# Squares of odd groups on VectorE in the first stage, and the second own variance behind the stage

**Trace summary.** How to read it: one execution, slowest core, us unless ns; L and a number is a source line. 1 busy time by engine, 2 the same in 40 slices (tenths; PEclk the granted TensorE clock), 3 DMA queues, 4 the chain that set the end, 5 groups by cost and what they waited for, 6 DMA issues and landing times.

```text
span 343.2 us, 8978 instructions; the slowest of 8 cores (338.6 to 343.2 us)
## 1 busy us (share of the span) xinstructions
PE 290.8 (85%) x3772; PEld 178.0 (52%) x3772; DVE 214.4 (62%) x503; ACT 188.5 (55%) x361; POOL 43.7 (13%) x66
## 2 busy tenths in 40 slices
PE   2787679899999997787679789969887997999996
PEld 1242136666766666424566545545445655565563
DVE  1246837888888886546499637744556667645452
ACT  1399775777766772157345234558566473534441
POOL 8001200000000000060020001112320311211211
PEclk9999789999999999789658559999999998999999
DMA  6999100000000000000000000000000000010000
GB/s 150 285 268 184 27 0 7 4 4 4 4 4 4 5 5 4 0 2 0 0 1 0 2 0 1 2 0 0 3 1 2 1 2 0 0 25 0 0 14 13
DMA packets 4377, 8.81 MB, mean 26 GB/s; under 512 B 2512, under 2 KB 3152, under 8 KB 4208
## 3 DMA queue, kind: packets, MB, share of 16 engines
q1 hardware_dynamic: 4336, 8.23, 10.1%
HBM read 7.82 MB, written 0.40 MB: 24 GB/s over the span
## 4 chain that ended last, share of the span: by engine, by line
PE 61%; DVE 18%; ACT 8%; issue 7%; DMA 3%; POOL 1%; SPq 0%; DVEq 0%; ACTq 0%
PE P L1128 10%; PE P L776 7%; PE P L720 6%; PE P L763 4%; PE P L1153 4%; PE P L714 4%; PE P L1150 4%; PE P L993 3%; DMA x1f<-in_patches 3%; PE P L1045 3%; DVE dz_rows L1583 3%; PE P L1032 3%; DVE dsum L1546 2%; PE P L877 2%; DVE masked L1727 2%
## 5 line engine op out<-in xcount | busy, mean ns | idle before, releaser
L1452 ACT ACTIVATE su<-P 128x448 f32<-128x448 f32 (+3 forms) x48 | 23.8, 498 | 37.1 <-PE P L1128 34.8
L1128 PE MATMUL P<-xm,wmh 128*128 128x448 f32 (+3 forms) x96 | 36.1, 378 | 3.6 <-ACT su L1452 1.8
L1399 ACT ACTIVATE pt<-P 112x672 f32<-112x672 f32 (+3 forms) x44 | 26.1, 642 | 19.6 <-PE P L1032 19.2
L1844 DVE TENSOR_TENSOR hh<-su,P 128x448 f32<-128x448 f32 (+3 forms) x48 | 26.4, 561 | 11.7 <-ACT su L1452 10.1
L1128 PE MATMUL P<-xm,wml 128*128 128x448 f32 (+3 forms) x96 | 33.1, 347 | 0.0
L993 PE MATMUL P<-kx,qx 128*112 128x336 f32 (+4 forms) x80 | 28.4, 434 | 3.8 <-DVE mx L1727 2.3
L1727 DVE CUSTOM_DVE_ANT_0 masked<-P,con 112x336 f32<-112x336 f32 (+5 forms) x56 | 24.8, 469 | 7.1 <-PE P L993 6.9
L1206 ACT ACTIVATE si<-P,fraw 128x512 f32<-128x512 f32 (+1 forms) x26 | 17.4, 669 | 21.6 <-PE P L714 21.5
L776 PEld LDWEIGHTS P<-dz_rows,xs_rows 64*64 64x64 f32 x784 | 21.3, 133 | 10.4 <-DVE dz_rows L1583 10.4
L1128 PEld LDWEIGHTS P<-xm,wmh 128*128 128x128 f32 (+1 forms) x96 | 18.1, 188 | 16.3 <-issue 9.8
L776 PE MATMUL P<-dz_rows,xs_rows 64*64 64x128 f32 x784 | 24.4, 272 | 1.0 <-DVE dz_rows L1583 1.0
(11 more groups left out here) (232 smaller groups left out, 647.7 us busy)
## 6 DMA issues: line engine op xcount, KB each, us to landing
x1f<-in_patches SPq DMA_DIRECT2D x2, 768.0 KB, 12.5
mraw<-in_w SPq DMA_DIRECT2D x2, 724.0 KB, 19.8
con<-in_con SPq DMA_DIRECT2D x1, 991.0 KB, 16.5
x1f<-in_patches SPq DMA_DIRECT2D x1, 832.0 KB, 14.6
rope<-in_rope SPq DMA_DIRECT2D x1, 588.0 KB, 16.9
x1f<-in_patches SPq DMA_DIRECT2D x1, 512.0 KB, 10.2
own<-in_own SPq DMA_DIRECT2D x1, 392.0 KB, 10.7
w<-in_w SPq DMA_DIRECT2D x1, 384.0 KB, 20.8
```

Source lines behind the costliest of these rows:

```text
L1128: last = mm(P[0:m, b + n % 2, 0:width(c)], w[:, o:o + m], xm[j][:, tok_cols(c)], start=(w is wmh), stop=(w is wml))
L1399: nc.scalar.activation(pt[0:TP, kb % 2, 2 * hp:2 * hp + 2, q0:q1], P[0:TP, b:b + 2, unread:unread + q1 - q0], ACT.Exp, scale=float(HD) ** ...
L1452: nc.scalar.activation(su[0:r, n % 2, 0:w], P[0:r, 2 + n % 2, 0:w], ACT.Silu).then_inc(S["silu_done"], 1)
L1844: V.tensor_tensor(hh[0:r, g % 2, m % 3, 0:w], su[0:r, m % 2, 0:w], P[0:r, 4 + m % 2, 0:w], ALU.mult).then_inc(S["hh_ready"], 1)
```

**Old kernel.**

| | before |
|---|---|
| time, median of 3 runs | 345.26 us (343.85 to 345.73) |
| profiled execution: its own time; span of its slowest core | 344.99 us; 343.2 us |
| busy, share of the span: PE, DVE, ACT, POOL | 85%, 62%, 55%, 13% |
| first squares on ScalarE start | 11.80 us |
| last normalised write (128 columns) ends | 40.51 us |
| first silu of the second stage starts | 42.81 us |
| four 512-column matmuls of a group on TensorE: at 21.49 us; at 39.47 us, after 1.73 us idle | 1.08 us; 1.97 us |

**Task.**

```python
h = patches @ W + b                                  # 16 x 784 tokens of 64 features
h = h + recall(layernorm(h))                         # a two-layer residual net: one AdamW step on it
                                                     # from the gradient over ALL tokens, then applied
h = h + ffn(layernorm(h))                            # attention and 8 experts, top 2

def _layernorm(x, axis=-1, eps=1e-05):
    m = jnp.mean(x, axis=axis, keepdims=True)
    v = jnp.var(x, axis=axis, keepdims=True)
    return (x - m) / jnp.sqrt(v + eps)
```

**Patch.** The squares of odd groups move from ScalarE to VectorE. VectorE first writes centred tokens plus bias to SBUF (in a buffer that the second stage uses later), squares that copy, and uses the same copy for the group's normalised write. It does so for group g+1 at the head of its step for even g. ScalarE makes the squares of even group g+2 between the logarithm and the exponential of group g. The first own variance stays ahead of the write of group 7; the second moves behind the last group's write. The casts to `sel` and `selp` move from the start of the second stage into its group 1.

```diff
--- before.py
+++ after.py
@@ -348,7 +348,8 @@
             "weights_split": "DVE: low part of weight block n (SPLIT)",
 
             "hc_ps": "PE: centred tokens of group g",
-            "hsq_ready": "ACT: their squares",
+            "hsq_ready": "ACT: their squares, of an even group",
+            "hsq_odd": "DVE: the same, of an odd group",
             "var_ps": "PE: variance of each token, on every feature's row",
             "log_ready": "ACT: ln(variance + eps)",
             "rs1_ready": "ACT: 1 / standard deviation",
@@ -733,7 +734,7 @@
             def variances(g):
 
 
-                pe.wait_ge(S["hsq_ready"], g + 1)
+                pe.wait_ge(S["hsq_odd" if g % 2 else "hsq_ready"], g // 2 + 1)
 
                 if OWN_FROM + 2 <= g < OWN_FROM + 2 + OWN:
                     pe.wait_ge(S["own_saved"], g - OWN_FROM - 1)
@@ -1234,13 +1235,13 @@
             squares(0)
             for g in range(GROUPS):
                 w = GROUP_W[g]
-                if g + 1 < GROUPS:
-                    squares(g + 1)
                 act.wait_ge(S["var_ps"], g + 1)
                 if g >= 2:
 
                     act.wait_ge(S["x1f_ready"], g - 1)
                 curve(logv[g % 2], 4 + g % 4, ACT.Ln, eps_ln[:], 1.0, w).then_inc(S["log_ready"], 1)
+                if g % 2 == 0 and g + 2 < GROUPS:
+                    squares(g + 2)
                 act.wait_ge(S["log_ready"], g + 1)
                 nc.scalar.activation(rs1[g % 2][:, 0:w], logv[g % 2][:, 0:w], ACT.Exp, scale=-0.5).then_inc(S["rs1_ready"], 1)
                 if OWN_FROM <= g < OWN_FROM + OWN:
@@ -1519,24 +1520,41 @@
                 V.scalar_tensor_tensor(low, raw, lnw[:, ln:ln + 1], high.bitcast(F32), ALU.mult,
                                        ALU.subtract).then_inc(S["weights_split"], 1)
 
+            def own_variance(i):
+
+                dve.wait_ge(S["own_saved"], i + 1)
+                variance(h_of[i], True, S["own_var"], link, st[i], own_sq[i][:], own_mid[i][:])
+
+            def with_bias(g):
+
+                return (error, dsum)[g // 2 % 2][:, 0:GROUP_W[g]]
+
+            def squares(g):
+
+                w = GROUP_W[g]
+                if g >= 4:
+                    dve.wait_ge(S["x1f_ready"], g - 3)
+                dve.wait_ge(S["hc_ps"], g + 1)
+                link(V.tensor_scalar(with_bias(g), P[:, g % 4, 0:w], bias_tok[:], None, ALU.add))
+                V.tensor_tensor(hsq[1][:, 0:w], with_bias(g), with_bias(g), ALU.mult).then_inc(S["hsq_odd"], 1)
+
             for g in range(GROUPS):
-
-                if g in OWN_AT:
-                    i = OWN_AT.index(g)
-                    dve.wait_ge(S["own_saved"], i + 1)
-                    variance(h_of[i], True, S["own_var"], link, st[i], own_sq[i][:], own_mid[i][:])
+                w = GROUP_W[g]
+                if g % 2 == 0 and g + 1 < GROUPS:
+                    squares(g + 1)
+                if g == OWN_AT:
+                    own_variance(0)
                 dve.wait_ge(S["rs1_ready"], g + 1)
-                V.scalar_tensor_tensor(x1f[:, cols_of(g)], P[:, g % 4, 0:GROUP_W[g]], bias_tok[:],
-                                       rs1[g % 2][:, 0:GROUP_W[g]], ALU.add, ALU.mult).then_inc(S["x1f_ready"], 1)
+                if g % 2:
+                    ins = V.tensor_tensor(x1f[:, cols_of(g)], with_bias(g), rs1[1][:, 0:w], ALU.mult)
+                else:
+                    ins = V.scalar_tensor_tensor(x1f[:, cols_of(g)], P[:, g % 4, 0:w], bias_tok[:], rs1[0][:, 0:w], ALU.add, ALU.mult)
+                ins.then_inc(S["x1f_ready"], 1)
+            own_variance(1)
             for i in range(OWN):
 
                 dve.wait_ge(S["own_rstd"], i + 1)
                 V.tensor_tensor(x1_of[i], own_mid[i][:], over_tiles(st[i][:, 3, :]), ALU.mult).then_inc(S["own_ready"], 1)
-
-            dve.wait_ge(S["later_loaded"], 16 * len(LATER_LOADS))
-            dve.wait_ge(S["set_done"], 1)
-            V.tensor_copy(sel[:], con[:, C_SELH:C_SELH + 768].rearrange("p (o r) -> p o r", o=6))
-            V.tensor_copy(selp[:], con[0:40, C_PAIR:C_PAIR + PAIRS * 128].rearrange("p (o r) -> p o r", o=PAIRS))
 
             def before_first(g):
 
@@ -1608,6 +1626,10 @@
                 if g == 0:
                     dve.wait_ge(S["xt_ps"], 2)
                     V.tensor_copy(xt[:, tok_cols(1)], P[:, XT_BANK + 1, 0:width(1)]).then_inc(S["xt_saved"], 1)
+                if g == 1:
+                    dve.wait_ge(S["later_loaded"], 16 * len(LATER_LOADS))
+                    V.tensor_copy(sel[:], con[:, C_SELH:C_SELH + 768].rearrange("p (o r) -> p o r", o=6))
+                    V.tensor_copy(selp[:], con[0:40, C_PAIR:C_PAIR + PAIRS * 128].rearrange("p (o r) -> p o r", o=PAIRS))
                 if 2 <= g <= len(SPLIT) + 1:
                     low_part(g - 2)
             before_first(GROUPS - 1)
@@ -1871,7 +1893,7 @@
 
 LOAD_FROM = [0, 1, 3, 6, 9, GROUPS]
 PATCH_LOADS = len(LOAD_FROM) - 1
-OWN_AT = (7, 10)
+OWN_AT = 7
 
 MEMORY_TURN = "omm" + "ppppqppq" + "xxxxq" * 4 + "x" * 6 + "d"
 SCORE_TURN = "u" + "x" * 6 + "s" + "sxx" * 18 + "ssst"
```

**Outcome.** The kernel now needs 2.4% more time.

The changed kernel took 353.87 us (median of 4 runs, 352.01 to 354.31) beside 345.5 us for the kernel before in the same comparison: a ratio of 1.0241, with a 95% interval of 1.0178 to 1.0304. That is 8.4 us slower. The profiled execution took 354.19 us, and its slowest core spanned 352.5 us.

What follows compares the result with a forecast made beforehand. The prediction took ScalarE to bound the first stage before, and a loop through all engines after. Stage +5.5 and about 1 us behind it gave 345.3 + 6.5 = 351.8 us; 0.7 for the clock made 352.5, range 349 to 356.5.

Steps and rivals of the forecast that it cites:

- One turn of the loop takes 4.7 us instead of 3.6: First stage: copy, square, variance, logarithm, exponential and write run serially, 4.7 us per two groups against 3.6; five turns add 5.3 us.
- The even exponential behind the square costs 0.8 us at the start and 1 to 2 us around the own images' matmuls: First stage, ScalarE: the even group's exponential stands behind a square needing a later matmul, about 0.8 plus 1 to 2 us.
- The first own variance stretches one turn by about 1 us: First stage, VectorE: the first own variance still stands ahead of a write and lengthens one turn by about 1 us.
- The old place of the second variance cost about 2 us of stalls, which come back: First stage: the old schedule held both own variances, with some 2 us of stalls, credited to the change.
- The stage grows by 5.5 us, and 0.7 for the clock: First stage: the sum of its terms, about +5.5 us, with 0.7 us added separately for a slower TensorE clock.
- Behind the stage about 1 us shows: Ahead of the own tokens' transposes: second variance, GpSimd's power and product run serially; stage-two start hides all but about 1 us.
- TensorE's clock may fall in its idle time; 0.7 us were added: First stage: TensorE idles about 2 us a turn; at 1.2 GHz each turn grows by up to 0.9 us; 0.7 added.
- The moved casts cost nothing: Second stage: the two moved casts fit a VectorE gap, 0 us.
- ScalarE stays the bound and 3.4 us are saved: First stage, rival: the loop is hidden and six squares off ScalarE save 3.4 us, 341.9 us; chance of faster 0.03.

**Why the kernel became slower, and what the prediction had right and wrong.**

**The main cause is a serial loop through three engines.** VectorE made an odd group's squares only behind the write of the odd group before, and the next odd write needed them. One turn, two groups, took 5.4 us on the changed kernel's slowest core (odd writes at 18.09, 23.49, 29.29, 34.76, 39.77 and 45.31 us) and 5.3 us as a mean of the cores. Over the same groups the kernel before needed 4.0 us for two, and 3.6 us in its steady part, where ScalarE was the bound. On the slowest cores ScalarE's waits for variances rose from 0.3 to 13.3 us. From first squares to first silu the stage took 35.5 us instead of 29.6, a mean over the cores. With the squares alone on VectorE and the second variance and the casts where they had been, the kernel took 354.27 us, 1.0241 of the time before, as much as with the whole change. With the same instructions and the squares issued one odd group sooner, the stage took 32.2 us and the kernel 350.97 us; with both own variances out of the stage too, the stage took 27.8 us, less than before the change. So the longer stage lies in the order of the work and not in its amount. But no order tried here made the kernel as fast as before: with both variances behind the stage the run-up took 19.0 us instead of 12.1, and the kernel 350.01 us.

Point by point:

- *One turn of the loop takes 4.7 us instead of 3.6.* Right for a turn with TensorE at 2.4 GHz: the first turn took 4.64 us on seven of the eight cores. The other four turns took up to 6.33 us on these cores and 5.0 to 5.8 us on the slowest one, with matmuls at 1.2 GHz, the own images' matmuls or the own variance in them; these are the terms that follow. The Trainium skill's page "VectorE: DVE Perf Modes", section "The TRN2 errata — SBUF-src ops pay a fixed extra latency per instruction", gives 691 ns measured for a 512-column fp32 tensor_tensor add; the trace's square took 0.69 us, and it agrees.
- *The even exponential behind the square costs 0.8 us at the start and 1 to 2 us around the own images' matmuls.* Somewhat too large. With the exponential ahead of the square the stage shrank by 1.5 us, and the kernel by nothing that could be measured.
- *The first own variance stretches one turn by about 1 us.* Right for the changed kernel: on the slowest core the exponential of group 7 was ready at 33.90 us and the write came at 34.76, 0.9 us later; on core 4 it was 1.4 us (31.39 and 32.77). The loop was hiding the rest of it. With the squares ahead, taking this variance out of the stage shortened the stage by 4.3 us.
- *The old place of the second variance cost about 2 us of stalls, which come back.* Nearly: moving that variance alone took 1.5 us off the stage.
- *The stage grows by 5.5 us, and 0.7 for the clock.* It grew by 5.9, clock included. But the terms as written (5.3 for five turns, 0.8, 1 to 2, 1, less 2) add up to 6.1 to 7.1 us and not to 5.5, so that this sum came so near is in part luck.
- *Behind the stage about 1 us shows.* This term was mis-sized: the run-up to the first gradient grew by 2.4 us, with the squares moved and without. The variance, GpSimd's power and the product end so late that the transposes come 4.4 us behind the first silu. Against the profiled core of the kernel before about 1 us shows: there TensorE ran at 1.2 GHz and reached the transposes 3.2 us after the silu. Six other cores reached them in 2.3 us (42.41 less 40.09 on core 4, at 2.4 GHz), so on them about 2 us show. On four cores of the changed kernel matmuls behind the wait ran at 1.2 GHz as well (1.12 us for two), and their run-up took 14.7 to 16.3 us instead of the 13.8 to 13.9 of the other four. Besides, GpSimd's power took 1.78 us and not the 1.48 of the trace before.
- *TensorE's clock may fall in its idle time; 0.7 us were added.* The direction and size hold for the stage: filler matmuls raised the mean granted clock there from 0.89 to 0.95 and took 0.8 us off it. The kernel with the fillers took 354.39 us, so no gain showed in the whole.
- *The moved casts cost nothing.* Right by the trace, though no run moved them alone. On core 4 they stand at 61.09 us, in a place where VectorE idled 0.94 us in the kernel before, and from the first gradient's matmuls to the second's it took 7.18 us with them and without.
- *ScalarE stays the bound and 3.4 us are saved* was the strongest way to the other side. With the loop open and both variances elsewhere the stage did become shorter than before, 27.8 us, but not by 3.4 us.

In sum 352.5 us were forecast and 353.87 measured, within the range of 349 to 356.5. The mechanism, the serial loop, was the one forecast. The single term that missed most is the run-up's, by 1.4 us.

The expectation for issuing the squares one odd group sooner failed in a way worth a note. I subtracted the loop's whole cost and forgot that a wait hidden under the loop comes to light when the loop is gone. The stage took 32.2 us where 28 to 30 were expected, and the kernel 350.97 us instead of 345 to 347. ScalarE's 1.46 us of idle time before the square of group 6, whose matmul stands behind the own images' matmuls, stayed as well.

**What to carry to other kernels.**

- When work moves to an idle engine, write down one full turn: what that engine waits for just behind the new work, and whether this in turn waits for the new work. If so, the turn is the sum of all latencies (4.7 us here) and no engine's busy time tells it; issue the new work one turn earlier in the engine's order. Here that gave back 3.4 of the 5.9 us that the stage had grown.
- A delay that is hidden under a longer loop returns when the loop is shortened. Price both together: the first own variance held its write back by 0.9 to 1.4 us in the loop, and taking it out of the opened loop shortened the stage by 4.3 us.
- A stall behind a stage should be set against the fastest core's run-up, not that of the core that the profile happened to pick.

**What the runs showed of the hardware.**

**TensorE's clock fell behind a wait of 2.2 us in one run and held behind one of 2.6 us in another.** On the slowest core of the changed kernel TensorE ran at 2.4 GHz (0.59 us for two matmuls), waited 2.23 us for the squares of group 3, and then ran at 1.2 GHz (1.07 us for two). On the slowest core of the kernel with the exponential ahead of the square it waited 2.61 us at the same place and stayed at 2.4 GHz. So the length of the one wait does not tell what the clock does. The rows of the changed kernel, then that of the other:

```profile
17.40 0.59 PE L721 MATMUL P<-x1f,w_tok 64*64 64x512 f32 x2
...
20.22 1.00 PE L715 MATMUL P<-hsq,con 64*64 64x512 f32 x2 [2.23 <-DVE hsq L1539]
...
21.00 1.07 PE L715 MATMUL P<-hsq,con 64*64 64x512 f32 x2
```

```profile
20.46 0.65 PE L715 MATMUL P<-hsq,con 64*64 64x512 f32 x2 [2.61 <-DVE hsq L1539]
```

The Trainium skill's page "TensorE: Matmul & The Clock Gate", section "What's actually happening", says that a hardware monitor sets the clock by how busy the array has been of late; that the filler matmuls raised the stage's mean granted clock from 0.89 to 0.95 agrees.

**GpSimd's power of 112x7 elements took 1.48 us in some places and 1.78 us in others.** On its slowest core both powers of the kernel before took 1.48 to 1.49 us; both of the changed kernel 1.78 to 1.79. In the rows of the changed kernel a VectorE instruction that reads two SBUF operands (the write of group 7 at 34.76 us, the product at 48.88 us) was under way when the power began. In the kernel before it was a write that reads PSUM and one SBUF operand. The runs agree: with the second variance put back ahead of group 10's write, which reads PSUM, its power took 1.48 us, and with both variances behind the stage the first power, begun beside a reduction, took 1.49 and the second, begun beside the product, 1.78. The Trainium skill's page "SBUF — State Buffer", section "SBUF: two separate sides", says that such a VectorE instruction and GpSimd exclude each other from a shared pair of ports, and that the one that comes later waits. The longer times fit this. But with the squares issued sooner and both variances behind the stage, a two-operand square began at 41.91 us while a power was under way (40.85 to 42.34 us), and it took its usual 0.63 us without waiting for the power's end. So what VectorE does at the start of the power goes with its duration, but an exclusion over the whole instruction is not shown.
